# Latent attention: two scalings of the token rows moved from VectorE to GpSimd

## The chip, the cores and the metric

The kernel runs on one core of a Trainium2 chip. The metric is the device time of one execution in microseconds (us). The kernel before has a median of 1819.71 us over three runs. The engines have short names in the profile's rows: PE is TensorE (PEld its weight loads), DVE is VectorE, ACT is ScalarE, POOL is GpSimd, SP is SyncE.

## What is computed

Two transformer layers over 64 sequences of 128 tokens with 128 features: cross attention, latent attention and a mixture of experts in the first layer, wide cross attention and a second mixture in the second. Only the latent attention is touched by the change. Cut to what matters:

```python
def _layernorm(x, axis=-1, eps=1e-05):
    m = jnp.mean(x, axis=axis, keepdims=True)
    v = jnp.var(x, axis=axis, keepdims=True)
    return (x - m) / jnp.sqrt(v + eps)
def rmsnorm(x, w, eps=1e-06):
    return w * (x * jax.lax.rsqrt(jnp.mean(x * x, axis=-1, keepdims=True) + eps))
def mla_attention(x, Wq, Wdkv, Wuk, Wuv, Wo, ln_g, ln_b):   # 16 heads of 8, latent width 64
    q = (x @ Wq.T)
    latent = layernorm(x @ Wdkv.T, ln_g, ln_b)
    k, v = latent @ Wuk.T, latent @ Wuv.T
    q, k = apply_rope(q), apply_rope(k)
    ...
x = _layernorm(x)                       # first scaling of a row
x = x + mla_attention(rmsnorm(x, norm1_w), ...)   # rmsnorm: second scaling
```

So each token's row is scaled twice before the projections: once by the root of its variance (with its mean taken off), once by the root of its mean square.

## The kernel before

`narrow_attention` is built twice, first for the cross attention (tiles named `a_...`), then with `latent=True` for the latent attention (`m_...`). The latter takes the stretch from about 377 to 842 us of the span. Each engine has its own instruction stream, written out by hand, and streams meet at semaphores only.

The 64 sequences make 16 groups of four. A group is walked in four steps b = 0 to 3, one sequence each; `step` of each engine says what the engine does in a step. Beside the attention of the present group g (maxima, scores, exponentials, values, output), a step makes one or two pieces of preparation for a later group, by the table `slots` (line 285): in step 0 `q` and `qs` of group g+1, in step 1 `k` and `ks`, in step 2 `v` of g+1 and `x` of g+2, in step 3 `lat` and `latT` of g+2. The last two groups have no g+2, so 14 groups prepare one.

The path of a group's rows, before the change:

1. Step 0: VectorE takes mean and variance (`norm_stats`, lines 649 and 656). GpSimd makes the root (`rows`, lines 854 and 856), result `m_rstd`.
2. Step 1: VectorE applies it, `norm_rows`, line 665: four instructions of 128x128 from `X` into `Y` (shown as `YW`), with `m_aggr` and `m_rstd` as factors for each row. ScalarE squares the rows and sums them (`squares`, line 574). GpSimd makes the root of the mean square (line 856), result `m_rr`.
3. Step 2: VectorE applies it, `rms_rows`, line 673: four instructions from `YW` into `m_xn`. TensorE transposes `m_xn` (line 379, the `x` of the slots), in the second half of the step: in TensorE's stream the scores of the second half stand behind it. ScalarE makes the upper half of the result, `m_xh` (line 551), VectorE the rest, `m_xl` (line 682), and in step 3 TensorE multiplies both by the latent weights.

GpSimd also turns `q` and `k` (`rope`): it adds `m_t1` and `m_t2` (line 885), waits for ScalarE's upper half and subtracts it (line 891, results `m_ql` and `m_kl`). For `k` the root of the squares stands between the two. VectorE makes the two products ahead of that (line 696, with `cos_k` and `sin_k` for `k`). `m_ql` and `m_kl` are what SyncE's queue waits for to stack the operands of the next group by DMA.

VectorE also takes the maxima of the products that TensorE makes (`take_max`, line 732, two a step, from line 422's products), negates them (line 738), and adds the residual (line 770).

Of the kernel before, what the change touches and what calls it, by code (L numbers as in the profile page):

```python
# [11 lines left out]
ALU = mybir.AluOpType  # L12
# [7 lines left out]
GB = 4  # L20
# [42 lines left out]
def lin(g, mult, add=0):  # L63

    i, c = g
    return mult * c + add if i is None else i * (2 * mult) + (mult * c + add)


def shift(g, by):
    return g[0], g[1] + by  # L70


def is_first(g):
    return g[0] is None and g[1] == 0


def wait(engine, semaphore, value):

    if isinstance(value, int) and value <= 0:
        return  # L80
    engine.wait_ge(semaphore, value)


def settle(engine, c):


    engine.sem_inc(c["passed"], 1)
# [100 lines left out]
def narrow_attention(nc, c, X, Y, latent):  # L188
# [11 lines left out]
    USES = 8 if latent else 4  # L200

    SENT = 3 * 2 + 3
    with ExitStack() as ctx:
# [6 lines left out]
        def sem(name):  # L210
            return nc.alloc_semaphore(f"{tag}_{name}")
# [4 lines left out]
        stats, aggr = sb("stats", [P, GB, 6], F32), sb("aggr", [P, GB, 2], F32)  # L216
        var, rstd = sb("var", [P, GB], F32), sb("rstd", [P, GB], F32)
        xn = sb("xn", [P, GB, D], F32)
# [8 lines left out]
        if latent:  # L227
            sq, ms = sb("sq", [P, D], F32), sb("ms", [P, GB], F32)
            rv, rr = sb("rv", [P, GB], F32), sb("rr", [P, GB], F32)
# [18 lines left out]
        zeroed, x_norm, ln_agg, ln_rstd = sem("zeroed"), sem("x_norm"), sem("ln_agg"), sem("ln_rstd")  # L248
        ln_st = sem("ln_st")
        sq_done, ms_done, rms_r = sem("sq_done"), sem("ms_done"), sem("rms_r")  # L250

        used, hi_made, evac = sem("used"), sem("hi_made"), sem("evac")
# [24 lines left out]
        def use(g, what):  # L277

            if latent and is_first(g):
                return [w for w, k in start].index(what)  # L280
            back = 1 if what in ("x", "lat", "latT") else 0
            return lin(g, USES, first_use + order.index(what) - back * USES)
# [354 lines left out]
        def _(dve):  # L637
# [6 lines left out]
            def norm_stats(g):  # L644
                if not latent:
                    tokens_here(dve, g)
                    settle(dve, c)
                for b in range(GB):
                    dve.bn_stats(stats[:, b, :], X[:, bass.ds(lin(g, GB, b), 1), :]).then_inc(ln_st, 1)
                for b in range(GB):  # L650
                    dve.wait_ge(ln_st, lin(g, GB, b + 1))
                    if b == 0:
                        wait(dve, ln_rstd, lin(g, 1, 0))
                        wait(dve, x_norm, lin(g, GB, 0))
                    settle(dve, c)
                    dve.bn_aggr(aggr[:, b, :], stats[:, b, :]).then_inc(ln_agg, 1)  # L656

            def norm_rows(g):
                dve.wait_ge(ln_rstd, lin(g, 1, 1))
                if not latent:  # L660
                    wait(dve, used, use(g, "x") - USES + 1)
                for b in range(GB):
                    n = bass.ds(lin(g, GB, b), 1)
                    dst = Y[:, n, :] if latent else xn[:, b:b + 1, :]
                    dve.tensor_scalar(dst, X[:, n, :], aggr[:, b, 0:1], rstd[:, b:b + 1], ALU.subtract,
                                      ALU.mult).then_inc(x_norm, 1)

            def rms_rows(g):
                dve.wait_ge(ms_done, lin(g, 1, 1))
                if not is_first(g):  # L670
                    dve.wait_ge(lat_lo, lin(g, 1, 0))
                for b in range(GB):
                    dve.tensor_scalar(xn[:, b:b + 1, :], Y[:, bass.ds(lin(g, GB, b), 1), :], rr[:, b:b + 1], None,
                                      ALU.mult).then_inc(rms_r, 1)

            def part(what, g, p):

# [95 lines left out]
            def begin():  # L773
                dve.memset(pV[:], 0.0).then_inc(zeroed, 1)
                dve.memset(mx[:], 0.0).then_inc(zeroed, 1)
                dve.memset(var[:], 0.0).then_inc(zeroed, 1)
                dve.wait_ge(zeroed, 3)
                for what, k in start:
                    if what == "x" and (not latent or k == 0):
                        norm_stats((None, k))  # L780
                        norm_rows((None, k))
                        if latent:
                            norm_stats((None, 1))
                    if latent and what == "x":
                        rms_rows((None, k))
                    if what == "latT" and k:
                        take_max((None, 0), 0, 0)
                    if what == "lat":
                        latent_stats((None, k))
                    part(what, (None, k), k)  # L790
                    if what == "latT" and k == 0:
                        norm_rows((None, 1))
                if not latent:
                    take_max((None, 0), 0, 0)
                take_max((None, 0), 0, 1)
                negate((None, 0), 0)

            def step(g, p, b, nxt, nxt2):
                gn, pn, bn = (g, p, b + 1) if b < GB - 1 else (shift(g, 1), 1 - p, 0)
                gp, pp, bp = (g, p, b - 1) if b else (shift(g, -1), 1 - p, GB - 1)  # L800
                more = nxt or b < GB - 1
                before = b > 0 or not is_first(g)
                two = earlier(g, b, 2)
                keep_max(g, b)
                what, gw, far = slot(b, 0, g, nxt, nxt2)
                if what == "lat":
                    latent_stats(gw)
                elif what:
                    part(what, gw, (p + far) % 2)
                if two and not latent:  # L810
                    output_lo(*two)
                if more:
                    take_max(gn, bn, 0)
                if two and latent:
                    output_lo(*two)
                if what == "lat":
                    part(what, gw, (p + far) % 2)
                if b == 0 and nxt2:
                    norm_stats(shift(g, 2))
                if b == 1 and nxt2:  # L820
                    norm_rows(shift(g, 2))
                if latent and b == 2 and nxt2:
                    rms_rows(shift(g, 2))
                if two:
                    residual(*two)
                if more:
                    take_max(gn, bn, 1)
                    negate(gn, bn)
                what, gw, far = slot(b, 1, g, nxt, nxt2)
                if what:  # L830
                    part(what, gw, (p + far) % 2)
                if before:
                    divide(gp, bp)
                for piece in pieces(g, b, nxt2):
                    piece_lo(*piece)
# [12 lines left out]
        def _(pool):  # L848
# [11 lines left out]
            def rows(g):  # L860
                wait(pool, x_norm, lin(g, GB, 0))
                root(g, lambda: pool.wait_ge(ln_agg, lin(g, GB, GB)), row_root(g), aggr[:, :, 1], rstd[:],
                     1.0, LN_EPS, var[:], ln_rstd)

            def row_root(g):
                return lin(g, per, 1) if not latent else own_count(g, "rows")

# [4 lines left out]
            def squares(g):  # L872
                root(g, lambda: pool.wait_ge(sq_done, lin(g, GB, GB)), own_count(g, "squares"), ms[:], rr[:],
                     1.0 / D, RMS_EPS, rv[:], ms_done)

            def latents(g):
                root(g, lambda: pool.wait_ge(lat_agg, lin(g, GB, GB)), own_count(g, "lat"), laggr[:, :, 1], lrstd[:],
                     1.0, LN_EPS, lvar[:], lat_rstd)
# [19 lines left out]

            def begin():
                rows((None, 0))  # L900
                squares((None, 0))
                latents((None, 0))
                rope("qs", (None, 0))
                rows((None, 1))
                rope("latT", (None, 0))
                squares((None, 1))
                rope("ks", (None, 0))
                latents((None, 1))
                rope("latT", (None, 1))

            def step(g, p, b, nxt, nxt2):
                if b == 0 and nxt2:
                    rows(shift(g, 2))
                for half_ in (0, 1):
                    what, gw, far = slot(b, half_, g, nxt, nxt2)
                    if what:
                        rope(what, gw, shift(g, 2) if what == "ks" and nxt2 else None)

            pool.wait_ge(zeroed, 3)
            if latent:  # L920
# [1982 lines left out]
```

## Time and profile before

| what | value |
|---|---|
| median of 3 runs | 1819.71 us (1818.80 to 1823.86) |
| profiled execution, first to last instruction (its span) | 1818.3 us |
| fastest run, beside that span | 1818.80 us |
| busy: TensorE, VectorE, ScalarE, GpSimd | 1468.8, 1324.1, 1168.5, 790.0 us |
| mean granted TensorE clock over the span | 0.917 |

The page gives one execution on the slowest core; for the profiled execution it lists the span alone as its own time. Busy shares are averages over stages with different limits, so the latent attention is read by itself: the windows give the busy time of each engine in a stretch, the timeline gives single instructions (start and duration in us, and in brackets the idle time of the engine before it and what ended that). A matmul's end is modelled.

### The profile page before, as it was taken

The numbers are of one execution on the slowest core, as the hardware profiler recorded it, in microseconds if no ns is written. First come the engines' busy times: TensorE is split into PE (matmuls) and PEld (weight loads), VectorE is DVE, ScalarE is ACT, GpSimd is POOL, SyncE is SP. The second block draws the span as 40 slices with busy tenths as digits, with TensorE's granted clock in tenths as the row PEclk, the third lists the DMA queues.
The fourth block names the chain that finished last, engine by engine and source line by source line (L and its number), as shares of the span: only waits on it lengthen the run. The fifth ranks groups of instructions, "written<-read, shape, count | busy, mean of one in ns | idle before, by whom it ended". The sixth has DMA issues, their size and how long they took to land. (4 is left out here: it accounts for less than half of the span.)

```text
span 1818.3 us, 61954 instructions
## 1 busy us (share of the span) xinstructions
PE 1468.8 (81%) x22193; PEld 1100.7 (61%) x22194; DVE 1324.1 (73%) x3697; ACT 1168.5 (64%) x2992; POOL 790.0 (43%) x836
## 2 busy tenths in 40 slices
PE   3999999937999999995217985999999986799990
PEld 2666666625666666664216872777767765677880
DVE  4887888748999999975544655788888885566665
ACT  2766666723565556555317984999999983577770
POOL 1000000022333333322873562448778777766660
PEclk9999999958999999997558996999999996899995
DMA  3222122000110011000112222001111112232228
GB/s 93 63 60 62 58 72 61 27 9 28 37 37 26 31 37 37 25 32 11 42 60 71 75 59 57 25 14 49 46 49 37 37 34 64 86 100 87 74 69 278
DMA packets 120153, 100.94 MB, mean 56 GB/s; under 512 B 18387, under 2 KB 111318, under 8 KB 119920
## 3 DMA queue, kind: packets, MB, share of 16 engines
q1 hardware_dynamic: 98000, 67.75, 12.9%
q0 software_dynamic: 12928, 25.60, 4.0%
q10 hardware_dynamic: 8992, 4.47, 0.8%
q8 instruction: 149, 2.44, 0.6%
q14 instruction: 84, 0.69, 0.1%
HBM read 43.44 MB, written 32.96 MB: 42 GB/s over the span
## 5 line engine op out<-in xcount | busy, mean ns | idle before, releaser
L2658 POOL DMA_INDIRECT e_back<-e_out_rows,e_G x142 | 147.2, 1037 | 77.2 <-issue 51.7
L1613 ACT ACTIVATE w_weights<-w_pS,w_ng 128x77 f32<-128x77 f32 x512 | 158.9, 359 | 21.7 <-DVE w_ng L1710 21.7
L581 ACT ACTIVATE m_PT<-m_pS 128x1024 f32<-128x1024 f32 x128 | 130.5, 1020 | 60.3 <-PE m_pS L451 58.5
L581 ACT ACTIVATE a_PT<-a_pS 77x1024 f32<-77x1024 f32 x128 | 130.6, 1020 | 48.1 <-PE a_pS L451 47.2
L732 DVE TENSOR_REDUCE m_mx<-m_pM 128x8 f32<-128x1024 f32 x128 | 155.6, 1216 | 6.3 <-PE m_pM L422 5.1
L1216 POOL DMA_INDIRECT e_rows<-re_R,re_index x128 | 130.0, 1016 | 55.3 <-issue 48.1
L2679 DVE TENSOR_TENSOR e_gl<-e_g,e_gh 128x512 f16<-128x512 f32 x142 | 98.3, 692 | 58.9 <-ACT e_g L2634 53.7
L854 POOL TENSOR_SCALAR a_var<-a_aggr 128x4 f32<-128x4 f32 x16 | 3.1, 194 | 290.3 <-DVE a_aggr L656 290.3
L1613 ACT ACTIVATION_READ_ACCUMULATOR w_weights<-w_pS,w_ng 128x1 f32 x512 | 122.1, 241 | 0.0
L2631 ACT ACTIVATE e_gh<-e_pU 128x512 f16<-128x512 f32 x142 | 84.9, 598 | 47.5 <-PE e_pU L136 47.5
L134 PE MATMUL e_pL<-YW,e_gh 128*128 x568 | 110.4, 222 | 1.7 <-DVE e_gl L2679 1.4
L1837 POOL TENSOR_TENSOR w_weights<-w_weights,w_rec 128x616 f32<-128x616 f32 x64 | 78.2, 1221 | 74.4 <-DVE w_rec L1715 74.0
L135 PE MATMUL e_pL<-YW,e_gh 128*128 x568 | 105.1, 223 | 0.1
L136 PE MATMUL e_pL<-YW,e_gl 128*128 x568 | 104.1, 221 | 0.0
L732 DVE TENSOR_REDUCE a_mx<-a_pM 128x8 f32<-128x616 f32 x128 | 101.1, 789 | 0.5 <-PE a_pM L422 0.5
L2262 POOL DMA_INDIRECT e_back<-e_out_rows,e_G x70 | 71.8, 1026 | 63.8 <-DVE e_out_rows L2413 49.5
L2401 DVE TENSOR_TENSOR e_gl<-e_g,e_gh 128x512 f16<-128x512 f32 x70 | 49.4, 706 | 48.4 <-ACT e_g L2197 46.0
L2634 ACT ACTIVATE e_g<-e_pU 128x512 f32<-128x512 f32 x142 | 84.1, 592 | 0.0
L134 PE MATMUL e_pU<-e_TH,YW 128*128 128x256 f16 x284 | 79.0, 278 | 1.5 <-DVE e_TL L2671 1.0
L136 PE MATMUL e_pU<-e_TH,YW 128*128 128x256 f16 x284 | 78.9, 278 | 0.0
L135 PE MATMUL e_pU<-e_TL,YW 128*128 128x256 f16 x284 | 78.9, 278 | 0.0
L2237 POOL DMA_INDIRECT e_rows<-e_R,e_index x64 | 63.1, 986 | 22.2 <-issue 17.7
(402 smaller groups left out, 5636.0 us busy)
## 6 DMA issues: line engine op xcount, KB each, us to landing
e_G<-e_rows SPq DMA_DIRECT2D x106, 132.0 KB, 2.3
e_B<-e_back SPq DMA_DIRECT2D x16, 512.0 KB, 6.9
X<-in_x SPq DMA_DIRECT2D x16, 256.0 KB, 3.3
Qs<-a_qh SPq DMA_DIRECT2D x64, 64.0 KB, 2.3
Qs<-m_qh SPq DMA_DIRECT2D x64, 64.0 KB, 2.1
Ks<-m_kh SPq DMA_DIRECT2D x32, 128.0 KB, 2.1
YW<-e_back SPq DMA_DIRECT2D x16, 256.0 KB, 3.1
w_stage<-in_late SPq DMA_DIRECT2D x16, 256.0 KB, 2.8
```

What stands on the lines that cost most here:

```text
L134: pe.matmul(out, lh, rh, start=first, stop=False, **kw)
L135: pe.matmul(out, lh, rl, start=False, stop=False, **kw)
L136: return pe.matmul(out, ll, rh, start=False, stop=last, **kw)
L581: act.activation(PT[:NK, b % 2, 8 * half:8 * half + 8, :], pS[:NK, :, :], ACT.Exp, scale=float(1.0 / np.sqrt(HD))).then_inc(exp_done, 1)
L732: dve.tensor_reduce(out=mx[:, 8 * half:8 * half + 8], in_=pM[:, :, :NK], op=ALU.max, axis=AX.X).then_inc(m_max, 1)
L1216: pool.indirect_dma_start(out=self.rows_dram, out_offset=bass.IndirectOffsetOnAxis(ap=self.index[:, q, b, r:r + 1], axis=0), in_=self.R[:, ...
L1613: ac = act.activation(weights[:, b % 2, n, :], pS[:, n // HB, n % HB, :KC], ACT.Exp, bias=ng[:, b % 2, n:n + 1], scale=-1.0, accum_out=sum ...
L1837: pool.tensor_tensor(weights[:, b % 2], weights[:, b % 2], rec[:, b % 2].rearrange("p (h o) -> p h o", o=1).to_broadcast([P, WH_, KC]), AL ...
L2631: act.activation(gh[:, u], pU[:, u], ACT.Gelu).then_inc(hi, 1)
L2634: act.activation(g32[:, half], pU[:, u], ACT.Gelu).then_inc(full, 1)
L2658: pool.indirect_dma_start(out=back, out_offset=bass.IndirectOffsetOnAxis(ap=G[:, r, s, D:D + 1].bitcast(I32), axis=0), in_=out_rows[:, r, ...
L2679: dve.tensor_tensor(gl[:, u], g32[:, half], gh[:, u], ALU.subtract).then_inc(lo, 1)
```

## The change

In the latent attention both scalings move from VectorE to GpSimd; VectorE's `rms_rows` goes, and its `norm_rows` stays for the cross attention only. In the steady state GpSimd issues `norm_rows` at the end of step 0 and `rms_rows` at the end of step 1, each for group g+2. VectorE gets a wait in front of the statistics, for the earlier group's mean and variance, which the engine's own scalings had implied. GpSimd waits for its own root (`ln_rstd`, `ms_done`) and, ahead of the second scaling, for its own first one (`x_norm`) and for `ll` of the group before (`lat_lo`), whose input shares the memory of `m_xn`.

```diff
             def norm_stats(g):
                 if not latent:
                     tokens_here(dve, g)
                     settle(dve, c)
+                else:
+                    wait(dve, ln_agg, lin(g, GB, 0))
...
             def norm_rows(g):
                 dve.wait_ge(ln_rstd, lin(g, 1, 1))
-                if not latent:
-                    wait(dve, used, use(g, "x") - USES + 1)
+                wait(dve, used, use(g, "x") - USES + 1)
                 for b in range(GB):
                     n = bass.ds(lin(g, GB, b), 1)
-                    dst = Y[:, n, :] if latent else xn[:, b:b + 1, :]
-                    dve.tensor_scalar(dst, X[:, n, :], aggr[:, b, 0:1], rstd[:, b:b + 1], ALU.subtract,
+                    dve.tensor_scalar(xn[:, b:b + 1, :], X[:, n, :], aggr[:, b, 0:1], rstd[:, b:b + 1], ALU.subtract,
                                       ALU.mult).then_inc(x_norm, 1)
-
-            def rms_rows(g):
...
-                if b == 1 and nxt2:
+                if b == 1 and nxt2 and not latent:
                     norm_rows(shift(g, 2))
-                if latent and b == 2 and nxt2:
-                    rms_rows(shift(g, 2))
...
+            def norm_rows(g):
+                pool.wait_ge(ln_rstd, lin(g, 1, 1))
+                for b in range(GB):
+                    n = bass.ds(lin(g, GB, b), 1)
+                    pool.tensor_scalar(Y[:, n, :], X[:, n, :], aggr[:, b, 0:1], rstd[:, b:b + 1], ALU.subtract,
+                                       ALU.mult).then_inc(x_norm, 1)
+
+            def rms_rows(g):
+                pool.wait_ge(ms_done, lin(g, 1, 1))
+                pool.wait_ge(x_norm, lin(g, GB, GB))
+                wait(pool, lat_lo, lin(g, 1, 0))
+                for b in range(GB):
+                    pool.tensor_scalar(xn[:, b:b + 1, :], Y[:, bass.ds(lin(g, GB, b), 1), :], rr[:, b:b + 1], None,
+                                       ALU.mult).then_inc(rms_r, 1)
...
             def begin():
                 rows((None, 0))
+                norm_rows((None, 0))
                 squares((None, 0))
+                rms_rows((None, 0))
                 latents((None, 0))
                 rope("qs", (None, 0))
                 rows((None, 1))
                 rope("latT", (None, 0))
+                norm_rows((None, 1))
                 squares((None, 1))
                 rope("ks", (None, 0))
+                rms_rows((None, 1))
                 latents((None, 1))
                 rope("latT", (None, 1))
...
                         rope(what, gw, shift(g, 2) if what == "ks" and nxt2 else None)
+                if b == 0 and nxt2:
+                    norm_rows(shift(g, 2))
+                if b == 1 and nxt2:
+                    rms_rows(shift(g, 2))
```

GpSimd's instructions of one group in the steady state, before, from the root of the variance in step 0 to the root of the latent rows in step 3:

```order
L854 TENSOR_SCALAR m_var<-m_aggr 128x4
L856 TENSOR_TENSOR m_rstd<-m_var,mhalf 128x4
L885 TENSOR_TENSOR m_t<-m_t 128x512
L891 TENSOR_TENSOR m_ql<-m_t,m_qh 128x512
L885 TENSOR_TENSOR m_t<-m_t 128x512
L854 TENSOR_SCALAR m_rv<-m_ms 128x4
L856 TENSOR_TENSOR m_rr<-m_rv,mhalf 128x4
L891 TENSOR_TENSOR m_kl<-m_t,m_kh 128x512
L854 TENSOR_SCALAR m_lvar<-m_laggr 128x4
```

The same place after the change (lines are those of the changed kernel):

```order
L841 TENSOR_SCALAR m_var<-m_aggr 128x4
L843 TENSOR_TENSOR m_rstd<-m_var,mhalf 128x4
L887 TENSOR_TENSOR m_t<-m_t 128x512
L893 TENSOR_TENSOR m_ql<-m_t,m_qh 128x512
L856 TENSOR_SCALAR YW<-X,m_aggr,m_rstd 128x128 x4
L887 TENSOR_TENSOR m_t<-m_t 128x512
L841 TENSOR_SCALAR m_rv<-m_ms 128x4
L843 TENSOR_TENSOR m_rr<-m_rv,mhalf 128x4
L893 TENSOR_TENSOR m_kl<-m_t,m_kh 128x512
L864 TENSOR_SCALAR m_xn<-YW,m_rr 128x128 x4
L841 TENSOR_SCALAR m_lvar<-m_laggr 128x4
```

The first four scalings stand behind `m_ql`, two instructions after their root; the second four stand behind `m_kl`, one instruction after theirs.

VectorE's instructions in step 1, before, from the rest of the output (`m_ol`) to the second product for `k`:

```order
L761 TENSOR_TENSOR m_ol<-m_pO,m_oh 128x128
L665 TENSOR_SCALAR YW<-X,m_aggr,m_rstd 128x128 x4
L770 TENSOR_TENSOR YW<-m_pO,YW 128x128
L732 TENSOR_REDUCE m_mx<-m_pM 128x8
L738 TENSOR_SCALAR ng<-m_mx 128x2x2x4
L696 TENSOR_TENSOR m_t<-m_pP,sin_k 128x512
```

In the changed kernel `m_ol` is followed by the residual at once; the four scalings are gone here, and the four of line 673 in step 2 likewise.

## Rows read from the trace of the kernel before

**Rows 1.** The page's first part: busy us, share of the span, instructions.

```profile
PE 1468.8 (81%) x22193; PEld 1100.7 (61%) x22194; DVE 1324.1 (73%) x3697; ACT 1168.5 (64%) x2992; POOL 790.0 (43%) x836
```

**Rows 2.** Windows: one group's halves; length, busy PE, PEld, DVE, ACT, POOL, clock.

```profile
578.55:590.90 12.35, 12.35 (x206) 8.27 (x206) 11.62 (x32) 8.56 (x19) 4.80 (x5) 1.00 0.08 26
590.90:604.62 13.72, 12.11 (x227) 9.17 (x227) 13.02 (x40) 6.72 (x11) 4.82 (x6) 1.00 0.12 40
```

**Rows 3.** Line 379, TensorE's transposes, 415 to 800 us: durations, waits (us, times).

```profile
L379 PE MATMUL m_pP<-ident,m_xn x56: 272/273/300, 439.5 to 778.6; 128*128 128x128 f32 x56
...
  DVE m_xn L673: 6.9, 14
```

**Rows 4.** Timeline of VectorE in steps 1 and 2 of one group.

```profile
587.69 1.38 DVE L665 TENSOR_SCALAR YW<-X,m_aggr,m_rstd 128x128 f32<-128x128 f32 x4
588.99 0.28 DVE L770 TENSOR_TENSOR YW<-m_pO,YW 128x128 f32<-128x128 f32 x1
589.19 1.21 DVE L732 TENSOR_REDUCE m_mx<-m_pM 128x8 f32<-128x1024 f32 x1
...
590.51 0.68 DVE L696 TENSOR_TENSOR m_t<-m_pP,sin_k 128x512 f32<-128x512 f32 x1
...
594.26 1.47 DVE L673 TENSOR_SCALAR m_xn<-YW,m_rr 128x128 f32<-128x128 f32 x4
...
597.26 0.75 DVE L682 SCALAR_TENSOR_TENSOR m_xl<-m_pP,small,m_xh 128x512 f16<-128x512 f32 x1
```

**Rows 5.** Timeline of GpSimd in the same steps.

```profile
587.05 1.17 POOL L891 TENSOR_TENSOR m_ql<-m_t,m_qh 128x512 f16<-128x512 f32 x1 [0.86 <-POOL m_t L885]
591.28 1.27 POOL L885 TENSOR_TENSOR m_t<-m_t 128x512 f32<-128x512 f32 x1 [3.06 <-DVE m_t L696]
...
592.91 1.02 POOL L856 TENSOR_TENSOR m_rr<-m_rv,mhalf 128x4 f32<-128x4 f32 x1
593.90 1.17 POOL L891 TENSOR_TENSOR m_kl<-m_t,m_kh 128x512 f16<-128x512 f32 x1
```

**Rows 6.** Timeline of TensorE in the same steps.

```profile
588.61 0.39 PE L422 MATMUL m_pM<-Ks,Qs 64*128 64x128 f16 x8
...
594.99 0.39 PE L422 MATMUL m_pM<-Ks,Qs 64*128 64x128 f16 x8
595.88 0.63 PE L379 MATMUL m_pP<-ident,m_xn 128*128 128x128 f32 x4 [0.50 <-DVE m_xn L673]
```

**Rows 7.** Timeline of ScalarE: the first two squares of the same group.

```profile
588.74 0.30 ACT L574 ACTIVATE m_sq<-YW 128x128 f32<-128x128 f32 x1
...
589.24 0.31 ACT L574 ACTIVATE m_sq<-YW 128x128 f32<-128x128 f32 x1
```

**Rows 8.** GpSimd's groups of instructions by shape: busy us, mean ns, idle before.

```profile
L1837 POOL TENSOR_TENSOR w_weights<-w_weights,w_rec 128x616 f32<-128x616 f32 x64 | 78.2, 1221 | 74.4 <-DVE w_rec L1715 74.0
L885 POOL TENSOR_TENSOR m_t<-m_t 128x512 f32<-128x512 f32 x32 | 40.5, 1266 | 63.2 <-DVE m_t L696 60.3 <-DMA Qs<-m_qh 2.9
...
L854 POOL TENSOR_SCALAR m_rv<-m_ms 128x4 f32<-128x4 f32 x16 | 3.1, 194 | 6.0 <-ACT m_sq L574 4.8
...
L2242 POOL MEMSET e_empty<- 128x264 f32 x1 | 0.3, 318 | 0.0
...
L2241 POOL MEMSET e_R<- 128x72 f32 x1 | 0.2, 159 | 37.4 <-POOLq L203 37.4
```

**Rows 9.** Timelines of GpSimd and VectorE at the start of the stage.

```profile
383.30 1.01 POOL L856 TENSOR_TENSOR m_rr<-m_rv,mhalf 128x4 f32<-128x4 f32 x1
384.34 0.88 DVE L673 TENSOR_SCALAR m_xn<-YW,m_rr 128x128 f32<-128x128 f32 x4 [1.62 <-POOL m_rr L856]
...
408.31 1.15 POOL L891 TENSOR_TENSOR m_kl<-m_t,m_kh 128x512 f16<-128x512 f32 x1 [0.81 <-ACT m_kh L563]
408.51 1.62 DVE L673 TENSOR_SCALAR m_xn<-YW,m_rr 128x128 f32<-128x128 f32 x4
```

More of the change, by code:

```diff
@@ L659, in norm_rows @@
                 dve.wait_ge(ln_rstd, lin(g, 1, 1))
-                if not latent:
-                    wait(dve, used, use(g, "x") - USES + 1)
+                wait(dve, used, use(g, "x") - USES + 1)
                 for b in range(GB):
                     n = bass.ds(lin(g, GB, b), 1)
-                    dst = Y[:, n, :] if latent else xn[:, b:b + 1, :]
-                    dve.tensor_scalar(dst, X[:, n, :], aggr[:, b, 0:1], rstd[:, b:b + 1], ALU.subtract,
+                    dve.tensor_scalar(xn[:, b:b + 1, :], X[:, n, :], aggr[:, b, 0:1], rstd[:, b:b + 1], ALU.subtract,
                                       ALU.mult).then_inc(x_norm, 1)
-            def rms_rows(g):
[L669 to L674, printed above, removed]
             def part(what, g, p):
@@ L778, in begin @@
                 for what, k in start:
-                    if what == "x" and (not latent or k == 0):
+                    if what == "x" and not latent:
                         norm_stats((None, k))
                         norm_rows((None, k))
[L782 to L785, printed above, removed]
+                    elif what == "x" and k == 0:
+                        norm_stats((None, 0))
+                        norm_stats((None, 1))
                     if what == "latT" and k:
@@ L790, in begin @@
                     part(what, (None, k), k)
-                    if what == "latT" and k == 0:
-                        norm_rows((None, 1))
                 if not latent:
```

## The prediction

> **What bounds the kernel now.** I read the page's busy line first, then the latent attention alone, since only it changes. Over the whole span TensorE leads VectorE (81% to 73%) and GpSimd has most room, 43% [rows 1]; that says nothing of one stage. The latent attention works group by group; one group runs from 578.55 to 604.62 us, 26.07 us. I cut it in two [rows 2]. In its first half, which holds steps 0 and 1 (one sequence each) up to the work on `ks`, TensorE is busy 12.35 of 12.35 us: it has no gap at all. VectorE has 11.62 of 12.35. In the second half TensorE is idle for 1.61 of 13.72 us and VectorE for 0.70. So neither engine alone is the bound: TensorE is in the first half, and in the second it waits for results that VectorE and GpSimd make.
>
> The wait that matters here stands in front of the transposes of `xn` (line 379) in step 2: the 14 groups that prepare a later one each waited for VectorE's second scaling (line 673), 6.9 us together [rows 3]. In the order of time the reader should see this [rows 4 to 6]: VectorE makes the four second scalings from 594.26 to 595.73; TensorE had finished the maxima before them at 595.38 (594.99 + 0.39) and begins the transposes only at 595.88, 0.15 after the last scaling. Those scalings are slow for a reason: GpSimd's `kl` runs until 595.07 (593.90 + 1.17), and the four took 1.47 us where the same four took 0.88 at the stage's start, when GpSimd stood idle [rows 9].
>
> **What is removed.** VectorE loses eight instructions in each of 14 groups: four first scalings, which hold it from 587.69 to 588.99 (1.30 us), and four second ones (1.47 us) [rows 4]. That is 2.77 us a group and 38.8 us in all, if it were on the path.
>
> The first four are not. Behind them VectorE adds a residual and takes the next maximum at 589.19, and that maximum needs TensorE's products of 588.61, which end at 589.00 [rows 4, 6]. TensorE has no gap before [rows 2], so these products can't come earlier. The maximum can start at about 589.06, and `sin_k` behind it ends 0.13 earlier. That is all that the first four give: 0.13 us a group, to the chain through `ks`. The second four do lie on the path, but they aren't dropped: they come back on GpSimd.
>
> **What is added, and where it stands.** The order of instructions shows that the scalings do not stand right behind their roots in the steady state. The first four stand behind `ql`, the second four behind `kl`. GpSimd's queue in a group is then: root, `t1` for q, `ql`, four scalings, `t1` for k, root, `kl`, four scalings.
>
> I call T the time of one scaling of 128x128 on GpSimd. No row shows one. From below: a 128x4 scaling takes 0.194 us, and filling memory costs 0.83 ns a column ((318 - 159) / (264 - 72)), so T is at least 0.194 + 124 x 0.00083 = 0.30. From above: the sum of two full streams takes 1.266 for 512 columns, or 2.11 ns a column beyond 0.194, so T = 0.46. Between them lies the product of one full stream and a few factors for each row, 1.221 for 616 columns, 1.68 ns a column: T = 0.40 [rows 8]. I take 0.40, since that is the nearest in kind (one stream, a factor for each row). The two factors read from memory could add something that none of these rows holds, so I carry the upper end to 0.60.
>
> The rows bind the choice of 0.40 more than any rule, but one rule pulls the other way. The Trainium skill, page "GPSIMD Engine Reference", section 3.1, has a loop body of at most two operations limited by the ports to about one element a cycle; that would be an estimate of 0.11 us for 128 columns, T near 0.30, and half my sum. No run shown here bears it out or refutes it.
>
> *First scalings.* They run from 588.22 (587.05 + 1.17) to 588.22 + 1.60 = 589.82. GpSimd is free there until `t1` at 591.28 [rows 5], so nothing queued behind them waits, up to T = 0.73. ScalarE's squares wait for them row by row. They began at 588.74 [rows 7] and follow each other every 0.50; the first row now comes at 588.62, the others every 0.40. So the squares and the exponential behind them hardly move. Price: 0.
>
> *Second scalings.* They begin where `kl` ends, 595.07, and end at 595.07 + 4 x 0.40 = 596.67 instead of 595.73: 0.94 later, less the 0.13 from above: **0.81 us** a group. TensorE stands in front of the transposes meanwhile, and the scores, the turn of the heads and the next maximum are queued behind them. ScalarE's `xh` and VectorE's `xl` (597.26) come just as much later; from there VectorE runs on with hardly a gap (0.70 us idle in that half), so the delay isn't made up before the next group. 14 x 0.81 = 11.3 us.
>
> *The start of the stage.* Group 0: the root ends at 384.31, four scalings took VectorE until 385.22; on GpSimd 384.31 + 1.60 = 385.91, +0.7. Group 1: `kl` ends at 409.46, VectorE was through at 410.13 (408.51 + 1.62); now 409.46 + 1.60 = 411.06, +0.9 [rows 9]. TensorE waits for both: +1.6. The added wait for the earlier mean and variance, in front of the statistics, is for work long done: 0.
>
> No DMA is issued or moved; the queue that stacks `q` and `k` waits for `ql` and `kl`, which keep their places. All other stages keep their instructions.
>
> **Sum.** 11.3 + 1.6 = +12.9 us. On the profiled execution's span that is 1818.3 + 12.9 = 1831.2. The median of the runs is 1.4 us above that span, so 1819.7 + 12.9 = **1832.6 us**. With other T the sum is 14 x (4T - 0.79) + 8T - 1.6: +6.5 at 0.30, +16.8 at 0.46, +25.7 at 0.60.
>
> **Rivals.**
> 1. *The rows run at the rate of a fill* (T near 0.30). Same mechanism, half the price: 1826.2. For it: one stream only, as in a fill. Against: every arithmetic row of GpSimd costs twice a fill's column or more [rows 8]. The rule from the GPSIMD page cited above is on this side.
> 2. *VectorE's relief pulls the chain forward* (the other side). If TensorE's full first half were only an appearance (a matmul shown as running while it waits for VectorE), `sin_k` would come earlier by the whole 1.30 instead of 0.13, and with it `t1`, `kl` and the second scalings: 1.17 us a group less, 16.4 us in all. That gives 1816.2 at T = 0.40 and 1809.8 at 0.30; it is faster by over 0.3% from T below 0.37. For it: VectorE is busy 24.64 of 26.07 us. Against: the gapless 12.35 us [rows 2]. The page "Perfetto Trace Analysis" of the Trainium skill, section "Optimizing Scalar/DVE Operations", says that offloading from a saturated VectorE to GpSimd may make sense, and warns that the two share a port. The second scalings, slow until `kl` ends [rows 4, 5], fit the warning; by the first half of the rule the time would be this rival's.
> 3. *Reading factors from memory is dear on GpSimd* (T of 0.6 to 1). At 1.0 the second scalings cost 4.00 - 0.79 = 3.21 a group, and the first ones end at 592.22 and push `t1` from 591.15 by 1.07: 14 x 4.28 + 6.4 = +66, 1886. For it: a power of 128x4 takes a whole 1.02 us [rows 5], so GpSimd can be slow for reasons other than size. Against: a scaling with constants takes 0.194.
> 4. *The delay is hidden.* If VectorE and TensorE had slack behind the transposes that the profile doesn't show, only the start would stay: 1821. Against: `xl` follows the transposes directly and VectorE is the later one in the half that follows.
>
> **Chances.** Forecast (T from 0.34 to 0.60): 55%. Rival 1: 17%, of which 3 come within 0.3% (5.5 us, about what a measurement here can tell from no change). Rival 2: 8%, 6 of it faster and 2 the same. Rival 3: 12%. Rival 4: 8%, the same. So slower 81%, same 13%, faster 6%. The range takes in rivals 1 and 4 and T a little over 0.60: 1821 to 1850; below it lies rival 2, above it most of rival 3.
>
> **What would show it.** Right: the new scalings on GpSimd last about 0.40; `kl` is followed by four of them without a gap; the wait of the transposes for them grows from 0.5 to about 1.3 us in each of 14 groups; TensorE's first half stays full; the period is 26.9. VectorE's busy time falls and its idle time grows by more. Wrong: a period under 26.07, `sin_k` earlier by 1 us against the `ks` products, or a T outside 0.30 to 0.60.

## The result and the profile after

The changed kernel takes 1857.28 us (median of four runs, 1853.74 to 1859.75) against 1821.78 for the kernel before on the same chip: a ratio of 1.0198, 95% interval 1.0177 to 1.0219. Timed again in the last experiments it was 1856.49 against 1818.47, ratio 1.0212 (1.0195 to 1.0229). It is slower, as forecast, but by some 35 us and not by 12.9, and outside the range.

The page's busy line answers to [rows 1]:

```profile
PE 1484.7 (80%) x22193; PEld 1110.4 (60%) x22194; DVE 1289.7 (69%) x3569; ACT 1169.1 (63%) x2992; POOL 876.1 (47%) x964
```

VectorE lost 128 instructions and 34.4 us of work, GpSimd took the 128 on and got 86.1 us for them. GpSimd's groups by shape (busy us, mean ns, idle before) give the price of each:

```profile
L856 POOL TENSOR_SCALAR YW<-X,m_aggr,m_rstd 128x128 f32<-128x128 f32 x64 | 50.0, 788 | 0.2
L864 POOL TENSOR_SCALAR m_xn<-YW,m_rr 128x128 f32<-128x128 f32 x64 | 37.6, 604 | 0.1
```

So T was 0.79 us for the first scalings and 0.60 for the second ones, where the prediction took 0.40 for both. VectorE's work beside them is not the reason: at the start of the stage, where VectorE stood idle, the four second scalings took the same 2.35 us as in the steady groups.

```profile
385.27 2.35 POOL L864 TENSOR_SCALAR m_xn<-YW,m_rr 128x128 f32<-128x128 f32 x4
...
389.61 0.75 DVE L674 SCALAR_TENSOR_TENSOR m_xl<-m_pP,small,m_xh 128x512 f16<-128x512 f32 x1 [5.52 <-ACT m_xh L551]
```

GpSimd's timeline of steps 0 and 1 of one group answers to [rows 5]:

```profile
607.11 1.16 POOL L893 TENSOR_TENSOR m_ql<-m_t,m_qh 128x512 f16<-128x512 f32 x1 [0.85 <-POOL m_t L887]
608.27 3.13 POOL L856 TENSOR_SCALAR YW<-X,m_aggr,m_rstd 128x128 f32<-128x128 f32 x4
611.37 1.27 POOL L887 TENSOR_TENSOR m_t<-m_t 128x512 f32<-128x512 f32 x1
...
614.00 1.16 POOL L893 TENSOR_TENSOR m_kl<-m_t,m_kh 128x512 f16<-128x512 f32 x1
615.14 2.35 POOL L864 TENSOR_SCALAR m_xn<-YW,m_rr 128x128 f32<-128x128 f32 x4
```

The second four begin where `kl` ends and run to 617.49. TensorE (first two rows) and VectorE in the same step, to be held against [rows 4, 6]:

```profile
615.06 0.39 PE L422 MATMUL m_pM<-Ks,Qs 64*128 64x128 f16 x8
617.64 0.63 PE L379 MATMUL m_pP<-ident,m_xn 128*128 128x128 f32 x4 [2.20 <-POOL m_xn L864]
...
610.45 0.68 DVE L688 TENSOR_TENSOR m_t<-m_pP,sin_k 128x512 f32<-128x512 f32 x1
...
616.75 0.20 DVE L730 TENSOR_SCALAR ng<-m_mx 128x16 f16<-128x16 f32 x1
619.03 0.75 DVE L674 SCALAR_TENSOR_TENSOR m_xl<-m_pP,small,m_xh 128x512 f16<-128x512 f32 x1 [2.08 <-ACT m_xh L551]
```

The wait in front of the transposes has grown from 0.50 to 2.20 us, and VectorE, now free early, waits 2.08 for what follows them. From the start of the group `sin_k` comes 0.13 us earlier than before (11.83 instead of 11.96), as forecast, but this does not reach `kl`: `t1`, in GpSimd's queue behind the first scalings, starts 0.24 us after the end of `sin_k` where it was 0.09, and `kl` ends 16.54 us into the group instead of 16.52. Over the 14 groups the wait for the second scalings was 6.9 us [rows 3]; line 379 from 440 to 850 us now shows:

```profile
  POOL m_xn L864: 30.7, 14
```

The windows of the two halves of that group (length, then busy PE, PEld, DVE, ACT, POOL, granted clock) answer to [rows 2]:

```profile
598.62:610.95 12.33, 12.33 (x206) 8.26 (x206) 10.63 (x28) 7.94 (x16) 7.46 (x9) 1.00 0.08 24
610.95:626.40 15.45, 12.20 (x228) 9.17 (x226) 11.74 (x36) 7.42 (x15) 7.60 (x11) 1.00 0.11 35
```

The first half is as long as before (12.33 us beside 12.35) and TensorE still has no gap in it; the whole loss, 1.73 us, stands in the second.

This group has a period of 27.78 us. Most groups have one of some 28.7, and that is something the prediction did not have at all. Windows of one such group, of the next, and of 3.41 us inside the first of them and past its end:

```profile
561.57:590.28 28.71, 26.00 (x426) 18.21 (x426) 22.70 (x62) 15.37 (x28) 15.05 (x19) 0.92 0.09 30
590.28:619.03 28.75, 25.74 (x444) 18.57 (x440) 22.43 (x63) 15.37 (x28) 15.07 (x19) 0.96 0.09 29
589.14:592.55 3.41, 3.41 (x35) 2.57 (x33) 1.26 (x4) 1.71 (x2) 0.00 (x0) 0.52 0.02 5
```

TensorE's granted clock falls to its lower level (1.2 of 2.4 GHz) there, for 3.41 us. TensorE's timeline shows what it did before and what the fall costs:

```profile
588.72 0.81 PE L379 MATMUL m_pP<-ident,m_xn 128*128 128x128 f32 x4 [2.19 <-POOL m_xn L864]
589.86 0.64 PE L443 MATMUL m_pS<-Qs,Ks 64*128 64x256 f16 x4
...
593.62 0.38 PE L443 MATMUL m_pS<-Qs,Ks 64*128 64x256 f16 x4
```

It had stood idle for 2.19 us in front of the transposes; the four products after them take 0.64, and 0.38 four microseconds later.

**The account of the profiled executions.** A period runs from one `xl` on VectorE to the next. The latent stage (first to last instruction on its tiles) went from 463.2 to 501.1 us, +37.9 of the span's +39.6. Of this, the stretch up to the third `xl` grew by 7.1 (63.7 to 70.9). The 13 periods behind it grew by 31.1 (338.8 to 369.9): 13 x 1.72 = 22.4 from the longer wait, and 8.7 in the nine of them that hold a fall, 0.97 each. The tail is 0.4 shorter. What the other stages add, 1.7, is within the spread of the runs.

### The profile page after: what moved, and what is told of

Read it like the earlier page. It is cut to its first block and busy times, and to the rows that moved or that the text cites. A ratio compares the mean times of both kernels' runs of the same rounds, so it can differ in the third digit from the quotient of the medians.

```text
span 1857.9 us, 61955 instructions
## 1 busy us (share of the span) xinstructions
PE 1484.7 (80%) x22193; PEld 1110.4 (60%) x22194; DVE 1289.7 (69%) x3569; ACT 1169.1 (63%) x2992; POOL 876.1 (47%) x964
```

## The experiments

"Clean" is the period of groups with the clock up; all values are in us, from one profiled execution each. A kernel's edit is shown as far as the steady groups need it, against the changed kernel; comments name the engine.

| kernel | second scaling | clean period | mean of 13 | stage |
|---|---|---|---|---|
| before | VectorE | 26.05 | 26.06 | 463.2 |
| changed | GpSimd, 4 x 0.60 | 27.78 | 28.45 | 501.1 |
| first scaling only on GpSimd | VectorE | 26.11 | 26.15 | 463.7 |
| second only on GpSimd | 4 x 0.61 | 27.75 | 28.27 | 496.0 |
| constants | 4 x 0.54 | 27.30 | 27.45 | 482.6 |
| one multiplication | 1.04 | 26.42 | 26.44 | 468.8 |
| one wide scaling | 1.50 | 26.93 | 26.95 | 476.9 |
| added products | 4 x 0.61 | 27.74 | 27.76 | 489.5 |
| second ahead of `kl` | 4 x 0.60 | 26.90 | 27.18 | 478.9 |
| one multiplication, ahead, first on VectorE | 1.04 | 25.54 | 25.66 | 453.1 |

Times of kernels with a single run, where they are not given below, beside the kernel before on the same chip: second only 1853.28, constants 1840.01 and added products 1848.28, beside 1819.59; second ahead of `kl` 1836.26, beside 1819.55; one wide scaling 1835.78, beside 1818.47.

**1. Only the first scaling moved.** The second goes back to VectorE:

```diff
-                if b == 1 and nxt2:
-                    rms_rows(shift(g, 2))                 # GpSimd
+                if latent and b == 2 and nxt2:
+                    rms_rows(shift(g, 2))                 # VectorE
```

> Only the first scaling is on GpSimd, the second is back on VectorE. Theory (the second scalings, queued behind kl, hold TensorE's transposes): period from xl to xl 26.05 to 26.4 us, no fall of the clock inside the steady groups, latent stage 464 to 469 us (before 463.2, changed 501.1). Rival (the first scalings, 0.79 us each, do most of the harm through ScalarE's squares and through t1): period above 27 us, stage above 480.

Period 26.11, stage 463.7, the clock up throughout, 1822.13 in its one run beside 1819.59. The first scalings, four times 0.79 us, cost 0.06 us a group. They are the dearer ones and yet almost free, because nothing in GpSimd's queue waits at the end of them but `t1`, which starts 0.22 us after the end of `sin_k` here and 0.09 after it in the kernel before.

**2. Only the second scaling moved.**

```diff
-                if b == 1 and nxt2 and not latent:
+                if b == 1 and nxt2:
                     norm_rows(shift(g, 2))                # VectorE
...
-                if b == 0 and nxt2:
-                    norm_rows(shift(g, 2))                # GpSimd
```

> Only the second scaling is on GpSimd, the first is back on VectorE. Theory (second scalings behind kl): period 27.5 to 27.8 us where the clock stays up, some 28.7 us where it falls, stage 490 to 499 us. Rival (first scalings do the harm): period below 26.6 us, stage below 472.

Clean period 27.75, several of 28.7, stage 496.0. The clean period loses 1.70 us with the second scaling alone, of 1.73 with both. GpSimd's timeline is the same at the place that matters:

```profile
608.83 1.16 POOL L898 TENSOR_TENSOR m_kl<-m_t,m_kh 128x512 f16<-128x512 f32 x1
609.98 2.36 POOL L869 TENSOR_SCALAR m_xn<-YW,m_rr 128x128 f32<-128x128 f32 x4
```

That both moved together are hardly worse than this one (27.78) has a reason: what the first move gives, 0.13 us at `sin_k`, and what it costs at `t1` nearly cancel.

**3. Constants in place of the factors.** This leaves the normalisation out.

```diff
-aggr[:, b, 0:1], rstd[:, b:b + 1], ALU.subtract,
+0.0, 1.0, ALU.subtract,
...
-rr[:, b:b + 1], None,
+1.0, None,
```

> Both scalings stay on GpSimd, but take constants in place of the factors of each row (so the rows are not normalised: this part is left out). Theory (a factor read from memory costs some 0.18 us an instruction, the stream itself 0.40): both kinds take about 0.40 us, period 26.8 to 27.1 us, few falls of the clock, stage 475 to 485. Rival (GpSimd is slow at the stream itself): 0.6 to 0.8 us as before, period 27.8 and 28.7, stage 501.

The theory of dear factors falls. Without factors the two kinds take, by shape:

```profile
L856 POOL TENSOR_SCALAR YW<-X 128x128 f32<-128x128 f32 x60 | 37.4, 649 | 0.0
L864 POOL TENSOR_SCALAR m_xn<-YW 128x128 f32<-128x128 f32 x60 | 30.5, 536 | 0.0
```

A factor costs some 0.07 us; the rest is the stream itself, and a second operation on it costs 0.11. The period followed the shorter time, 27.30, where the rival had 27.8 and more, so neither expectation holds whole. The granted clock still fell twice, in the first two of the 13 periods.

**4. One multiplication of 128x512.** Same place behind `kl`, the root spread over the columns; TensorE then waits for one signal in place of four:

```diff
-                for b in range(GB):
-                    pool.tensor_scalar(xn[:, b:b + 1, :], Y[:, bass.ds(lin(g, GB, b), 1), :], rr[:, b:b + 1], None,
-                                       ALU.mult).then_inc(rms_r, 1)
+                pool.tensor_tensor(xn[:], Y[:, bass.ds(lin(g, GB, 0), GB), :],
+                                   rr[:].rearrange("p (b o) -> p b o", o=1).to_broadcast([P, GB, D]),
+                                   ALU.mult).then_inc(rms_r, 1)
```

> The changed kernel with its four second scalings made as one multiplication of 128x512 by the root spread over the columns, at the same place behind kl. Theory (only the time at which the second scaling ends counts): one instruction of 1.05 to 1.27 us in place of 2.4, period 26.4 to 26.7 us, no fall of the clock in the steady groups, stage 471 to 476 us. Rival (GpSimd's place in the queue or its share of the memory port costs the time, not its duration): period above 27.3 us.

```profile
L863 POOL TENSOR_TENSOR m_xn<-YW,m_rr 128x512 f32<-128x512 f32 x15 | 15.6, 1040 | 0.0
```

Period 26.42, no fall of the clock, stage 468.8 (a little under what was expected), 1826.23 in one run. The same work at the same place in 1.04 us in place of 2.35 takes 1.36 off the clean period. So the time at which the second scaling ends counts, and not its place in the queue alone.

**5. One wide scaling by a constant** (the second normalisation left out), to tell a cost by the instruction from one by the column:

```diff
+                pool.tensor_scalar(xn[:], Y[:, bass.ds(lin(g, GB, 0), GB), :], 1.0, None, ALU.mult).then_inc(rms_r, 1)
```

> The changed kernel with its four second scalings made as one scaling of 128x512 by a constant (so the second normalisation is left out). Theory (a scaling on GpSimd costs by the column, about 2.8 ns each, more than a product of two streams): 1.5 to 1.7 us for the one instruction, period 26.8 to 27.0 us. Rival (a fixed cost of some 0.4 us an instruction): below 1.1 us, period 26.5 us or less.

```profile
L863 POOL TENSOR_SCALAR m_xn<-YW 128x512 f32<-128x512 f32 x15 | 22.6, 1503 | 0.0
```

The period of 26.93 is within the theory's range. With one scaling of 128 columns at 536 ns, (1503 - 536) / 384 = 2.5 ns a column: most of the cost is by the column, and one stream scaled by a constant is slower than the product of one stream with spread factors, 1.04 us for the same 512 columns.

**6. The same waits, with TensorE at work.** Eight products whose result the transposes overwrite:

```diff
                 if what == "x":
+                    if latent and p is None:
+                        for _ in range(8):
+                            pe.matmul(pP[:, :TG], c["ident16"][:], W.hi[:, 0:TG], start=True, stop=True)
```

> The changed kernel, with eight products of 512 columns added on TensorE in front of the transposes of step 2, whose result is overwritten: TensorE works while it would wait. Theory (the clock falls because TensorE stands idle there, and a fall costs a group 0.97 us): granted clock at its upper level in all steady groups, period 27.8 us in all 13, stage 492 us. Rival (the falls have another cause): periods of 28.7 remain, stage 501 or more.

TensorE's timeline at the transposes:

```profile
582.45 1.90 PE L379 MATMUL m_pP<-SH,ident 128*128 128x512 f16 x8
584.63 0.66 PE L382 MATMUL m_pP<-ident,m_xn 128*128 128x128 f32 x4 [0.28 <-POOL m_xn L867]
```

The windows of the 13 periods, of the changed kernel and then of this one (the clock is the sixth number after the length):

```profile
447.57:817.44 369.87, 330.60 (x5627) 235.23 (x5624) 292.13 (x806) 199.84 (x364) 195.73 (x247) 0.96 0.09 30
```

```profile
447.13:807.95 360.82, 343.04 (x5723) 235.74 (x5722) 290.68 (x806) 199.97 (x364) 196.15 (x247) 1.00 0.10 31
```

With more work the 13 periods are 9.05 us shorter: 27.74 in the clean ones, the clock up in all. The stage took 489.5 us, a little under the 492 expected. The two kernels were then timed side by side.

> The changed kernel itself, timed beside the one with the added products on the same chip: 1854 to 1860 us, some nine falls of the clock in the steady groups.

> The changed kernel with the eight added products in front of the transposes, timed. Theory (the falls of the clock cost 0.97 us each): 9 to 12 us under the changed kernel on the same chip, about 1847 us. Rival (the earlier single look was chance): within 3 us of the changed kernel.

1856.49 (1855.86 to 1859.28) and 1847.45 (1846.29 to 1849.45): 9.0 us less. The clean period is as long with the added products as without (27.74 and 27.78), so what is gained is the falls: they need the idle TensorE, and they cost a quarter of the loss. The wait alone does not make a fall, as four of the 13 groups had it without one. The changed kernel's second profile had seven of the long periods where the first had nine.

**7. The second scaling right behind its root.** On GpSimd it goes ahead of `kl`, and no longer stands at the end of step 1:

```diff
                         squares(between)
+                        rms_rows(between)
```

> The changed kernel with the four second scalings right behind their root, ahead of kl. Theory (the end of the second scalings sets the period, and kl has slack): 1.16 us earlier, period 26.6 us, few falls of the clock, stage 474 to 480 us. Rival (kl, now 2.4 us later, is what the next group's stacked operands wait for): TensorE waits in front of the maxima of step 3, period 27 us or more.

Period 26.90, between the two expectations (26.6, and 27 or more); stage 478.9, within the theory's; one fall of the clock. Both theories hold a part: the scalings end sooner, and the next group's maxima now wait for the DMA that stacks `kl`, as line 417 from 450 to 790 us shows:

```profile
  DMA Ks<-m_kl: 7.0, 12
```

That is 0.58 us in each of 12 groups, more than the 0.3 that is missing.

**8. A version from these parts.** First scaling on VectorE, second on GpSimd as one multiplication ahead of `kl` (the edits of 2, 4 and 7 together).

> First scaling on VectorE as in the kernel before; the second one on GpSimd as one multiplication, right behind its root and ahead of kl. Theory: the multiplication ends at about 595.1 on the clock of the kernel before, so the transposes no longer wait (0.5 us a group) and VectorE loses 1.47 us in step 2: period 25.5 us, stage 456 us, total 7 us less than before (1812). Rival (kl, now 1.1 us later, holds the stacking of the next operands): period 26.1 us or more, total 1820 or more.

1810.57 (1808.25 to 1812.95) against 1819.55: ratio 0.9947, interval 0.9934 to 0.9960. Timelines of GpSimd and TensorE, and what line 417 waited for from 450 to 760 us:

```profile
563.15 1.04 POOL L868 TENSOR_TENSOR m_xn<-YW,m_rr 128x512 f32<-128x512 f32 x1
564.15 1.16 POOL L899 TENSOR_TENSOR m_kl<-m_t,m_kh 128x512 f16<-128x512 f32 x1
...
564.46 0.66 PE L379 MATMUL m_pP<-ident,m_xn 128*128 128x128 f32 x4
...
  DMA Ks<-m_kl: 4.3, 12
```

The multiplication ends at 564.19 and the transposes follow the maxima without a wait; 0.51 us a group is gained, and the stage is 453.1, under the 456 expected. The rival's wait for `kl` is there too, 0.36 us in each of 12 groups, but the period stays below 26.1. It beats both kernels, the one before by 0.5%.

## Why the prediction was wrong

- **What bounds.** Right: TensorE's first half stayed full (12.33 of 12.33), and the wait in front of line 379 set the clean period. Experiments 1, 2 and 4 show it from three sides.
- **The order.** Right: the second scalings run from the end of `kl`, without a gap.
- **The term that was mis-sized: T**, "the time of one scaling of 128x128 on GpSimd", taken as 0.40 from the product with spread factors of [rows 8]. It measured 0.60 (and 0.79 for the first kind). The steady loss as the prediction wrote it, 4T - 0.79 a group, gives 2.35 - 0.79 = 1.56 with the measured four; the clean period grew by 1.73. The error was to call a full stream with a few spread factors the nearest row: the kind of instruction decided, not the number of streams (1.50 us beside 1.04 for 512 columns, experiments 5 and 4). The lower bound, 0.30, held but was far off; the "upper" one, 0.46 from two full streams, was no bound; the doubt about the factors (a cost that no row holds) reached 0.60, but for a wrong reason, since experiment 3 finds 0.07 a factor.
- **The rule on the other side.** The Trainium skill, page "GPSIMD Engine Reference", section 3.1, has a body of at most two operations at about one element a cycle. No run here comes near the 0.30 us worked out from it: 0.54 with one operation on a constant, 0.65 with two. The measurement decides, and rival 1 falls.
- **The first scalings.** The prediction had them at no cost on GpSimd and took off 0.13 us a group for VectorE's relief. The relief came at `sin_k`, but T = 0.79 passed the 0.73 up to which `t1` is free, and experiment 1 measures the whole move at +0.06 a group. This term was thus wrong by 0.19, which is the rest of the steady loss: 1.56 + 0.19 = 1.75, beside 1.73 measured.
- **The start of the stage.** Forecast +1.6; up to the second `xl` it grew by 5.0 (34.9 to 39.9). With the measured second scalings the prediction's own terms, 8T - 1.6, give 3.1, and the kernel of experiment 2 shows 3.2 there. The kernel of experiment 1 shows another 1.5: the first scalings, which the prediction left out of the start, stand on the path there too.
- **The step that was missing.** No term and no rival held a fall of TensorE's clock. 8.7 us of the account are that, and the timed pair gives 9.0. With the measured second scalings and nothing else the formula gives 14 x 1.56 + 3.1 = 25. The first scalings' relief that did not reach `kl` adds 14 x 0.17 = 2.4, the rest of the start 1.9 and the falls 8.7: 38 in all, beside the stage's 37.9.
- **Rivals.** Rival 2 (VectorE's relief pulls the chain forward) fell: experiment 1 relieves VectorE of the first scalings and the period grows by 0.06. Rival 4 (the delay is hidden) fell: the wait of the transposes grew by 1.70 and the clean period by 1.73. Rival 3, T of 0.6 and more, is nearest to what happened, at its lower edge, though its reason, dear factors, is not what experiment 3 found. With rival 2 the prediction cited that offloading from a saturated VectorE may make sense (the Trainium skill, page "Perfetto Trace Analysis", section "Optimizing Scalar/DVE Operations"). That is not refuted: experiment 8 offloads the second scaling and gains 0.5%. The 0.51 us a group is about the wait of 0.50 that is gone from in front of the transposes, so VectorE's load need not be the reason; the two were not told apart.

What stays open: why two groups in three had a fall and the others, with a wait as long (2.20 us in the clean group shown, 2.19 in the slow one), had none; and why a scaling on GpSimd takes longer than a product with spread factors.

## What to carry to other kernels

Work that moves to an engine with room costs what its last instruction costs the next waiter: the dearer four scalings cost 0.06 us a group at one place in the queue, the cheaper four 1.7 at another. Price a moved instruction by a row of the same operation and like size on the same engine, and where there is none, carry the bound well past the nearest other kind. When a change lengthens a wait of TensorE, look at the granted clock inside that wait's group as well as at the wait.

## What was not expected of the hardware

- A scaling of 128x512 on GpSimd by a constant took 1.50 us and a product of 128x512 with spread factors 1.04 us, though it has a second operand. A scaling of 128x128 took 0.54 with one operation on a constant, 0.65 with two, 0.60 and 0.79 with factors from memory.
- A wait of 2.2 us in a stretch that TensorE otherwise fills was followed, in nine groups of 13 in one profile and seven in another, by a fall of the granted clock (0.52 over 3.41 us in the one shown), at 0.97 us a group; with products in the place of the wait none was.
